# A first sequence with three homes and an order of its own, and the experts' lo parts on GpSimd

### What is the reference?

```python
x = x + xattn(layernorm(x), ctx, ctx, lens, Wq, Wk, Wv, Wo)
x = x + ffn(layernorm(x), ...)

def xattn(Q, K, V, valid_lens, Wq, Wk, Wv, Wo):
    q, k, v = heads(Q @ Wq), heads(K @ Wk), heads(V @ Wv)
    S = where(mask, q @ k.T / sqrt(32), -1e20)
    return merge(softmax(S) @ v) @ Wo

def ffn(h, ...):
    hidden = relu(h.mean(axis=1) @ gw1.T + gb1)
    top_vals, top_idx = top_k(hidden @ gw2.T + gb2, 2)
    gates = softmax(top_vals)
    # q, k, v and the output each: x @ Wm.T + sum_k gates[k] * ((x @ V[k].T) * S[k]) @ U[k].T + b
    q, k, v = svd_moe(h, "q") * 32 ** -0.5, svd_moe(h, "k"), svd_moe(h, "v")
    return svd_moe(merge(softmax(q @ k.T) @ v), "o")
```

### Which lines change?

The first sequence gets places of its own in the list for all its steps up to the gate and for most of its expert weights, and the times of all other steps are new too (`PERIOD` stays 2034). The first sequence's cross jobs use three homes for their stacks, `qsc` and the two slots of `qs`; the other sequences use `qsc`. The keys are split and stored in two halves, with two DMAs for each half instead of 32 for all, and lie in HBM in another layout. Values are stored and awaited tile by tile, and all but the first tile have later places. The loads of the query and value weights have semaphores of their own. The lo parts: ScalarE scales each side's rows a second time in place, and one GpSimd instruction subtracts both sides. Two constants' memsets go from GpSimd to VectorE.

```diff
+def home_of(b, i):
+    return i % 3 if b == 0 else 0
+
+def home_before(b, i):
+    if b == 0:
+        return (0, i - 3) if i >= 3 else None
+    return (b, i - 1) if i else (b - 1, DC - 1)
...
+        def cross_stack(b, i):
+            return (qsc[:], qs[:, 0], qs[:, 1])[home_of(b, i)]
...
-            def split_keys(step):
+            def split_keys(step, half):
                 for part, split in ((0, "k1_hi"), (1, "k1_lo")):
                     sp.wait_ge(split, sp.after(split, *step))
                     src = (K1_hi, K1_lo)[part]
-                    for h in range(H):
-                        at = h % HJ * DH
-                        queue.dma_start(k1_hbm[part, :, :, h, :], src[at:at + DH, h // HJ].bitcast(F32))\
-                             .then_inc(sems["k1_stored"], 16)
+                    queue.dma_start(k1_hbm[part, :, :, 4 * half:4 * half + 4, :],
+                                    src[:, :, 4 * half:4 * half + 4, :].bitcast(F32))\
+                         .then_inc(sems[f"k1_stored{half}"], 16)
...
                 for part in range(3):
-                    queue.dma_start(keys1[part * DH:(part + 1) * DH].rearrange("p c j k -> p (c j) k").bitcast(F32),
-                                    k1_hbm[part % 2, :, b]).then_inc(sems["keys1_loaded"], 16)
+                    queue.dma_start(keys1[part * DH:(part + 1) * DH].bitcast(F32),
+                                    k1_hbm[part % 2, :, :, b, :].rearrange("(j d) c k -> d c j k", d=DH))\
+                         .then_inc(sems["keys1_loaded"], 16)
...
             def q1_rows(step, b, i):
-                before = (b, i - 1) if i else (b - 1, DC - 1)
-                act.wait_ge("scoresT_full", act.after("scoresT_full", "csT", *before, HJ - 1))
+                before = home_before(b, i)
+                if before:
+                    act.wait_ge("scoresT_full", act.after("scoresT_full", "csT", *before, HJ - 1))
...
             def q1(step, b, i, dc):
-                pe.wait_ge("weights_loaded", 16 * 10)
+                pe.wait_ge("wq1_loaded", 16)
...
             def context_values(step, n):
                 first, end = CTX_TILES[n]
-                pe.wait_ge("context_loaded", 48)
+                pe.wait_ge("context_loaded", 32)
+                pe.wait_ge("wv1_loaded", 16)
...
             def uv_hi(step, b, p):
-                nc.scalar.activation(uv_stack[:, 0, :], UVS_sb[:, n, 0:D], ACT.Copy,
-                                     scale=gate_signed[0:UV_ROWS, b % 2, 0:1]).then_inc(sems["uv_rounded"], 1)
-                act.wait_ge("s_signed", act.after("s_signed", *step))
-                nc.scalar.activation(uv_stack[:, 1, :], UVS_sb[:, n, D:2 * D], ACT.Copy,
-                                     scale=s_signed[:, n, 0:1]).then_inc(sems["uv_rounded"], 1)
+                for side in range(2):
+                    rows = UVS_sb[:, n, side * D:(side + 1) * D]
+                    if side:
+                        act.wait_ge("s_signed", act.after("s_signed", *step))
+                    factor = s_signed[:, n] if side else gate_signed[0:UV_ROWS, b % 2]
+                    nc.scalar.activation(uv_stack[:, side, :], rows, ACT.Copy, scale=factor[:, 0:1])\
+                        .then_inc(sems["uv_rounded"], 1)
+                    act.wait_ge("uv_rounded", act.after("uv_rounded", *step, k=side + 1))
+                    nc.scalar.activation(rows, rows, ACT.Copy, scale=factor[:, 1:2]).then_inc(sems["uv_scaled"], 1)
...
-            def uv_lo(step, b, p):
-                n = UV_SLOT[b, p]
-                for side, factor in enumerate((gate_signed[0:UV_ROWS, b % 2, 1:2], s_signed[:, n, 1:2])):
-                    dve.wait_ge("uv_rounded", dve.after("uv_rounded", "uv_hi", b, p, k=side + 1))
-                    nc.vector.scalar_tensor_tensor(uv_stack[:, side, :], UVS_sb[:, n, side * D:(side + 1) * D], factor,
-                                                   uv_stack[:, side, :].bitcast(F32), ALU.mult, ALU.subtract)\
-                        .then_inc(sems["uv_split"], 1)
+            def uv_lo(step, b, p):
+                n = UV_SLOT[b, p]
+                pool.wait_ge("uv_scaled", pool.after("uv_scaled", "uv_hi", b, p))
+                nc.gpsimd.tensor_tensor(uv_stack[:].rearrange("p s n -> p (s n)"), UVS_sb[:, n, 0:2 * D],
+                                        uv_stack[:].rearrange("p s n -> p (s n)").bitcast(F32), ALU.subtract)\
+                    .then_inc(sems["uv_split"], 1)
```

The order of the first sequence, in short:

```diff
+    "context_values": {(0,): -4865, (1,): -943, (2,): 108, (3,): 229, (4,): 361},
+    "context_keys": {(0, 0): -3752, ..., (3, 1): -2140},
+    "split_keys": {(0,): -2652, (1,): -188},
+    "context_v": {(0,): -2623},
+    "context": {(0,): -1673},
+    "q1": {(0, 0, 0): -2131, ..., (0, 3, 3): -1227},
+    "csc": {(0, 0, 0): -1208, ..., (0, 3, 3): -428},
+    "csT": {(0, 0, 0): -897, ..., (0, 3, 3): -210},
+    "out1": {(0, 0, 0): -238, ..., (0, 3, 3): 28},
```

More of the change, by code:

```diff
@@ L86 @@
-    "shift": (1207, 1650, 2236, 2749),
-    "shift_move": (1227, 1732, 2288, 2827),
[5 rows of a table removed]
[L93 to L98, removed]
@@ L99 @@
-    "out2": (3308, 3325, 3345, 3345, 3431, 3460, 3470, 3475, 3502, 3545, 3564, 3585, 3627, 3629, 3641, 3679),
-    "residual2": (3360, 3534, 3617, 3683),
+    "context": (-1662,),
+    "context_v": (-1386,),
+    "load": (-2048,),
+    "stats": (-1957, -1953, -1951, -1933),
+    "deviation": (-1832, 72),
+    "normalize": (-1773, 115),
+    "xpose": (-1750, -1742, -1741, -1706, 126, 142, 158, 168),
+    "q1": (-1688, -1686, -1684, -1681, -1675, -1657, -1648, -1630, -972, -960, -956, -931, -779, -759, -739, -717),
@@ new lines @@
+    "q1_split": (-1672, -1496, -929, -670),
+    "q1_rows": (-1653, -1136, -889, -480),
+    "q1_stack": (-1550, -1127, -738, -371),
+    "pick": (295,),
+    "uv_load": (336, 365, 512, 2549),
+    "csc": (-1512, -1504, -1478, -1464, -1048, -1045, -1031, -1022, -738, -719, -712, -695, -347, -316, -307, -306),
+    "cross_shift": (-1371, -999, -635, -298),
+    "cross_shift_move": (-1330, -987, -629, -266),
+    "csT": (-1229, -1223, -1208, -1184, -950, -940, -925, -915, -555, -529, -499, -499, -192, -168, -150, -129),
@@ new lines @@
+    "cpv": (-1118, -682, -440, -78),
+    "cacc": (-1118, -648, -388, -75),
+    "cden": (-1068, -573, -404, -85),
+    "cinv": (-1062, -1052, -1047, -1034, -541, -495, -473, -416, -376, -375, -373, -369, -85, -82, -58, -36),
+    "wm_load": (173, 478, 228, 3140),
+    "cdivide": (-881, -345, -232, -51, -13, 8, 32),
+    "out1": (-248, -91, -65, -40, -55, -32, -28, 17, -22, -21, -11, 27, 24, 37, 37, 37),
+    "residual1": (-18, 54, 54, 60),
+    "residual_bias": (1848,),
+    "token_sums": (158, 159, 159, 180),
@@ new lines @@
+    "gate_hidden": (208,),
+    "gate_top": (224,),
+    "uv_hi": (359, 435, 610, 2992),
+    "uv_lo": (385, 440, 682, 3086),
+    "weff": (401, 401, 414, 433, 543, 548, 581, 582, 712, 736, 738, 789, 3253, 3337, 3374, 3382),
+    "qk": (446, 466, 476, 500, 588, 598, 630, 669, 1026, 1047, 1080, 1136, 1161, 1194, 1236, 1243, 1377, 1402, 1411,
+        1433, 1497, 1557, 1591, 1659, 2116, 2151, 2155, 2155, 2262, 2265, 2269, 2273),
+    "qk_split": (531, 686, 1226, 1251, 1433, 1696, 2239, 2325),
+    "qk_rows": (905, 778, 1284, 1354, 1784, 1729, 2255, 2338),
@@ new lines @@
+    "qk_stack": (1040, 874, 1349, 1391, 1786, 1785, 2379, 2395),
+    "v": (750, 847, 882, 888, 770, 811, 882, 901, 917, 922, 961, 972, 970, 998, 999, 1013),
+    "v_bias": (904, 907, 985, 1030),
[4 rows of a table added]
+    "shift": (1317, 1936, 2355, 2913),
+    "shift_move": (1365, 2002, 2377, 2975),
[5 rows of a table added]
+    "psum": (1569, 1599, 1637, 1688, 1694, 1741, 2133, 2139, 2234, 2261, 2340, 2354, 2533, 2550, 2615, 2754, 2778,
+        2793, 3157, 3163, 3277, 3286, 3295, 3330),
+    "accout": (2099, 2510, 3003, 3437),
+    "den": (1836, 2354, 2950, 3391),
@@ L101 @@
+    "inv": (1871, 1890, 1913, 1928, 2359, 2360, 2380, 2381, 2960, 2960, 2999, 3002, 3413, 3450, 3460, 3460),
+    "divide": (2139, 2893, 3348, 3508, 3520, 3571, 3602),
+    "out2": (3452, 3486, 3556, 3578, 3712, 3712, 3723, 3758, 3762, 3766, 3778, 3818, 3908, 3912, 3932, 3938),
+    "residual2": (3582, 3776, 3827, 3967),
 }
 OWN = {
-    "context_keys": {(0, 0): -3961, (0, 1): -3931, (1, 0): -3721, (1, 1): -3504, (2, 0): -3467, (2, 1): -3296,
-        (3, 0): -3147, (3, 1): -3130},
-    "split_keys": {(): -2174},
@@ L110 @@
[L110 to L116, removed]
[4 rows of a table removed]
+    "context_keys": {(0, 0): -3752, (0, 1): -3229, (1, 0): -3140, (1, 1): -3087, (2, 0): -3021, (2, 1): -2917,
+        (3, 0): -2789, (3, 1): -2140},
+    "split_keys": {(0,): -2652, (1,): -188},
@@ new lines @@
+    "context_values": {(0,): -4865, (1,): -943, (2,): 108, (3,): 229, (4,): 361},
+    "context": {(0,): -1673},
+    "context_v": {(0,): -2623},
+    "wm_load": {(7, 3): 21356, (0, 0): -196, (0, 1): 323, (0, 2): 684},
+    "uv_load": {(7, 3): 16883, (0, 0): 352, (0, 1): 355, (0, 2): 506},
```

(104 more changed lines are left out.)

104 lines of the change are left out of this document (32 added, 72 removed), and 40 rows, old and new, of tables (CALENDAR, OWN).

### What does the profiler show before the change?

The page is one execution under the profiler, slowest core; times in us unless marked ns, Lnnn a source line. Parts: engine busy times, 40 slices in busy tenths (PEclk is TensorE's granted clock), DMA queues, the critical chain, the costliest instruction groups (busy, mean ns, idle before and its releaser), DMA issues.

```text
span 1587.8 us, 17048 instructions
## 1 busy us (share of the span) xinstructions
PE 1436.1 (90%) x5624; PEld 707.8 (45%) x5624; DVE 1091.5 (69%) x1780; ACT 818.1 (52%) x1426; POOL 619.5 (39%) x381
## 2 busy tenths in 40 slices
PE   5667799989998999989998999899998999799877
PEld 3332444444544454444544454445544454345322
DVE  2223556787778877887778777887778777786542
ACT  0221445565556655556547555666456554645531
POOL 3001102452445444542345245544445244554553
PEclk9865899999999999999999999999999999899867
DMA  5512222251232431342235223243134222512110
GB/s 189 124 28 84 85 52 54 71 159 42 74 104 76 112 81 50 101 121 71 57 90 150 52 75 102 63 109 84 51 101 134 63 58 56 136 39 76 45 50 27
DMA packets 73311, 130.81 MB, mean 82 GB/s; under 512 B 22710, under 2 KB 25398, under 8 KB 70151
## 3 DMA queue, kind: packets, MB, share of 16 engines
q1 hardware_dynamic: 69127, 128.66, 30.5%
q10 hardware_dynamic: 4096, 1.06, 0.3%
HBM read 66.08 MB, written 12.21 MB: 49 GB/s over the span
## 4 chain that ended last, share of the span: by engine, by line
PE 72%; DVE 12%; DMA 5%; SPq 4%; ACT 4%; issue 2%; POOL 0%; ACTq 0%; DVEq 0%; POOLq 0%
PE pj L1009 36%; PE sc L1063 7%; PE scT L1091 7%; PE acc L1120 6%; PE sc L1052 4%; DVE uv_stack L938 4%; DVE negmax L840 2%; PE pj L1038 2%; PE pj L1129 2%; PE scT L1084 2%; PE pj L1100 2%; PE pj L1003 2%; PE pj L1108 2%; SPq L466 1%; SPq L517 1%
## 5 line engine op out<-in xcount | busy, mean ns | idle before, releaser
L736 ACT ACTIVATE probs<-scT 128x512 f32<-128x512 f32 x512 | 290.7, 594 | 382.9 <-PE scT L1091 377.2
L840 DVE TENSOR_REDUCE negmax<-sc 128x1 f32<-128x512 f32 x512 | 343.2, 684 | 141.4 <-PE sc L1063 139.8
L616 POOL TENSOR_TENSOR probs_sum<-probs_sum,probs 128x1024 f32<-128x1024 f32 x128 | 301.3, 2372 | 59.5 <-ACT probs L736 59.3
L612 POOL TENSOR_TENSOR probs_sum<-probs 128x1024 f32<-128x1024 f32 x64 | 155.2, 2431 | 373.4 <-ACT probs L736 373.4
L1063 PE MATMUL sc<-ks,qs 96*128 96x512 f32 x512 | 283.6, 572 | 13.4 <-DVE negmax L840 6.5
L1091 PE MATMUL scT<-qs,ks 99*128 99x512 f32 x512 | 280.0, 579 | 13.4 <-DMA qs<-shift 10.1
L1009 PE MATMUL pj<-XT,Wqk 128*128 128x512 f32 x512 | 264.0, 602 | 0.1
L867 DVE RECIPROCAL inv_sum<-pj 128x128 f32<-128x128 f32 x256 | 224.1, 919 | 56.2 <-PE pj L1129 37.1
L1063 PEld LDWEIGHTS sc<-ks,qs 96*128 96x128 f32 x512 | 99.8, 198 | 133.5 <-issue 92.0
L1091 PEld LDWEIGHTS scT<-qs,ks 99*128 99x128 f32 x512 | 99.0, 197 | 128.0 <-issue 66.6
L1120 PE MATMUL acc<-probs,V 128*32 128x512 f32 x1024 | 140.1, 632 | 0.0
(11 more groups left out here) (95 smaller groups left out, 1782.5 us busy)
## 6 DMA issues: line engine op xcount, KB each, us to landing
Wqk<-in_WmT SPq DMA_DIRECT2D x16, 1024.0 KB, 6.1
Wvo<-in_WmT SPq DMA_DIRECT2D x16, 1024.0 KB, 5.7
UVS_sb<-in_UVS SPq DMA_DIRECT2D x64, 192.8 KB, 3.4
X<-in_x SPq DMA_DIRECT2D x8, 1024.0 KB, 6.3
qsc<-stage_lo SPq DMA_DIRECT2D x128, 64.0 KB, 2.0
qsc<-qsc SPq DMA_DIRECT2D x32, 256.0 KB, 3.1
qs<-stage_lo SPq DMA_DIRECT2D x128, 64.0 KB, 2.0
qs<-qs SPq DMA_DIRECT2D x32, 256.0 KB, 3.1
```

The source lines that it names most:

```text
L612: nc.gpsimd.tensor_tensor(probs_sum[:, pair], probs[:, 0, pair], probs[:, 1, pair], ALU.add)\
L616: nc.gpsimd.tensor_tensor(probs_sum[:, pair], probs_sum[:, pair], probs[:, kt % 2, pair], ALU.add)\
L736: nc.scalar.activation(probs[:, kt % 2, jj, :], scT[:, ST[step], :], ACT.Exp, scale=SCALE)\
L840: nc.vector.tensor_reduce(negmax[:, 0, n:n + 1], sc[:, SC[step], :], AX.X, ALU.max, negate=True)\
```

### How fast was the old version?

| what | value |
|---|---|
| median of 3 runs | 1584.63 us |
| the profiled execution's own time | 1589.63 us |
| its span | 1587.8 us |
| busy: PE / DVE / ACT / POOL | 1436.1 / 1091.5 / 818.1 / 619.5 us |
| PE busy from 0 to 60 us | 44.04 us |
| PE busy from 60 to 160 us | 59.56 us, granted clock 0.50 to 0.76 |
| PE busy from 200 to 1400 us | 1142.2 us, granted clock 0.94 to 0.99 |
| PE waits for stores of `uv_stack` by VectorE, 200 to 1588 us | 16.6 us, 10 times |
| PE waits for `qsc<-qsc` transfers up to 180 us | 17.1 us, 3 times |

### What happened to the run time?

New time over old: 0.9577, so faster.

The changed kernel takes 1518.37 us, the median of 4 runs (1515.14 to 1519.12), against 1584.03 us (1581.59 to 1590.57, 4 runs) for the kernel before on the same chip. The ratio is 0.9577, with a 95% interval of 0.955 to 0.9605. The profiled execution has a span of 1513.4 us, against 1587.8 us. The ratio of the change gives 67 us.

The account below looks back on a forecast made before the run. TensorE was taken to bound the steady part, a chain of keys, stacks and turns the first sequence. From 1585 us, about 50 us gained, 3 us charged for lo parts, retiming 10 us either way: forecast 1535 us, range 1512 to 1560 us.

Parts of the forecast that it names:

- First cross scores at 58 us, 16 us earlier: First sequence: first cross scores at about 58 us instead of 73.7 us, a gain of some 16 us.
- TensorE's start: Front of the first sequence: TensorE begins with values whose weights load one weight later, about 3 us.
- the four stores and the earlier weights: First sequence: four key stores replace 32 and q1 no longer waits for all weights, for the 16 us gain.
- Four jobs in 40 us instead of 75: First sequence's cross attention: three homes remove three 8 us restacking pauses; about 40 us instead of 75.
- a warmer clock: First sequence's four cross jobs: beyond 24 us of restacking, overlap and a warmer clock help reach about 40 us.
- Lo parts: 3 us once, hidden else: Experts' stacks come about 3 us later, 5.2 against 2.3 us; usually behind attention, so 3 us charged for the first sequence.
- its 1628 us: Strongest way to slower, over the whole kernel: 1585 - 50 + 93 gives 1628 us.
- what the move takes from VectorE: Experts' rows: VectorE loses two subtractions of about 0.83 us; ScalarE gains two 0.71 us activations, GpSimd one 2.4 us instruction.
- The retimed rest: within 10 us either way: Retimed steps outside the other terms: allowed to give or cost 10 us.
- The way to slower, all 32 stacks exposing 3 us: Experts' stacks: all 32 expose their 3 us, giving 1628 us; slower by over 0.5% had a 4% chance.

### Why was the prediction right, and where it was not?

Forecast were 1535 us, with a range of 1512 to 1560 us; measured are 1518.37 us against 1584.03 us before, a ratio of 0.9577, or 67 us. The path was right in its larger part, the first sequence. The time fell 17 us below the forecast because the rest brought more than the forecast gave it.

**The main cause.** Most of the gain is the first sequence's new front: three homes for the cross stacks, with an order that lets the four jobs overlap. With one home and the shared order put back, and all else kept, the kernel took 1568.88 us (ratio 0.9872 against 0.9577): 47 of 67 us were gone. The kernel before with the new front alone took 1542.65 us (ratio 0.9694), 48 of 67 us.

**First cross scores at 58 us, 16 us earlier.** They came at 57.4 us instead of 73.7. TensorE's start moved from 16 to 19.1 us, as forecast. But this was counted as a gain of the four stores and the earlier weights, and the order has the larger share: with 32 stores back in the changed kernel the scores came at 62.5 us, so in the new order the stores make 5 of the 16 us, and with one home and the shared order, but four stores, they came at 66.1 us and the output products only 1.3 us earlier than before. What an earlier start is worth depends on the jobs behind it.

**Four jobs in 40 us instead of 75.** They took 42 us (57.4 to 99.4, from the first scores to the start of the last block of output products) instead of 75.6. The forecast called the end of that stretch the last output product; at 149.3 us the last block only starts, and it runs for 15.4 us before and 12.2 us after. The three pauses of 8 us for restacking are gone from the chain. The forecast also counted on a warmer clock, and there it gave little: TensorE, busy 36.5 of the 40 us from 60 to 100 us, was granted 0.68 and 0.64 of its full clock there and 1.00 only from 100 to 120 us; before, busy 59.6 of the 100 us from 60 to 160 us, it was granted 0.50 to 0.76. Product block to product block, the gain is 50 us (149.32 to 99.37), where about 50 were forecast; at the first sums over the tokens for the gate, right behind the second layer norm, it is 53.2 us.

**Lo parts: 3 us once, hidden else.** The latency was right: the first stack takes 5.3 us from ScalarE's first activation (137.8 us) to the end of GpSimd's instruction (143.1 us), against 2.3 us before (184.0 to 186.3 us). But TensorE doesn't wait for that first stack. From those first sums for the gate to the first expert product it is 24.6 us, and 22.9 us with the lo parts back on VectorE and the same order, so 1.7 us where 3 were charged. The one wait for a stack of GpSimd comes at the very last stack: 6.5 us, where it is 5.1 us with VectorE, 1.4 us more. (The forecast of 1535 us leaves these 3 us out of its own sum, 1585 - 50 + 3 = 1538, and so does its 1628 us.)

**The step that failed: what the move takes from VectorE, counted as two subtractions of about 0.83 us each and given no time in the sum.** 0.83 us is a median, and it hid the cost. In the kernel before these 64 subtractions are busy 93.5 us, not the 53 us of 64 medians (busy us, mean ns of one | idle before):

```profile
L938 DVE SCALAR_TENSOR_TENSOR uv_stack<-UVS_sb,s_signed,uv_stack 96x512 fp32r<-96x512 f32 x32 | 55.4, 1732 | 0.0
...
L938 DVE SCALAR_TENSOR_TENSOR uv_stack<-UVS_sb,gate_signed,uv_stack 96x512 fp32r<-96x512 f32 x32 | 38.1, 1190 | 4.6 <-ACT uv_stack L645 4.4
```

They last up to 2.85 us, and 0.64 and 0.73 us at the least. They are stretched while GpSimd adds probabilities. In the new order, with the additions cut to 32 of 512 columns, the subtractions took 0.74 and 0.77 us on average, none over 0.94 us, and the gap between lo parts on VectorE and on GpSimd fell from 47 to 13 us. The stretch alone decides nothing, though: in the old order the subtractions are stretched as well, and taking them from VectorE brought nothing.

**The retimed rest: within 10 us either way.** Order and move behind the front brought 18 us by the ratios (0.9694 against 0.9577), and 20 us without the new front (0.9872 against 1), outside that term. So the total stayed in the range because the range was wider than this term. It is neither the move alone nor the order alone. With the front in place and the places of the kernel before for all that follows it (the old order), the lo parts on GpSimd gave 1543.67 us and on VectorE 1542.65 us, no difference. In the new order with the lo parts on VectorE it was 1570.0 us, 29 us slower than the old order (0.9876 against 0.9694). Only together do they gain. The waits show it: TensorE waits 16 us for stacks in the old order, whoever makes them; in the new order it waits 6.5 us if GpSimd makes them, all at the last stack, and 36.7 us if VectorE does. That the loss with VectorE in the new order needs GpSimd's long additions beside it is shown for its larger part, by the short additions; the 13 us that stay were not taken apart. Short additions in the old order were not tested. The order's single moves weren't either.

**The way to slower, all 32 stacks exposing 3 us.** It did not come: 31 of the 32 stacks were not waited for by TensorE's products in the changed kernel. In the old order 16 waits for them made 15.8 us, but VectorE's stacks made 16.4 us there.

**What was lost on the way.** In the old order 10 of the front's 53 us are given back between the first and the last sums over the tokens for the gate (1196.1 against 1186.2 us, one profiled execution each), and the tail gives 2 us. The forecast named no such loss, and its cause stays open; in the changed kernel the new order with GpSimd's lo parts more than makes up for it (1172.5 us in the same stretch).

### What carries over to other kernels?

Where a first or last iteration has nothing to overlap with, look at it by itself: a buffer that is rewritten between steps and hides well in the steady part can cost something each time there (8 us here), and idle buffers of a later stage can serve as its copies, if the order of the steps is changed too. Read minimum, median and mean of a group together: a mean twice the minimum was here the mark of another engine holding this one, and a cost taken from the median missed it. When work moves to an engine with another latency, time the order with it; here order and move are worth 18 us together, and nothing or a loss of 29 us one by one.

### What did the runs show of the hardware?

A VectorE instruction with two inputs in SBUF can be held while GpSimd adds two tensors in SBUF. Tiny ones show it best: the gate's product of two numbers a partition, `g<-stack_rows_sb,g`, in the changed kernel and then with GpSimd's additions of the probabilities cut to 32 of 512 columns (busy us, mean ns | idle before):

```profile
L1017 DVE TENSOR_TENSOR g<-stack_rows_sb,g 128x2 f32<-128x2 f32 x8 | 13.9, 1742 | 0.3
```

```profile
L1017 DVE TENSOR_TENSOR g<-stack_rows_sb,g 128x2 f32<-128x2 f32 x8 | 1.3, 161 | 0.3
```

An instruction of 0.16 us takes 1.74 us on average, eleven times as long, with GpSimd's full additions beside it. Instructions that read a single tensor don't: the row maxima from PSUM take 684 ns in both, and the sums over the tokens, which read SBUF, 681 ns in both. Nor do those with one input in SBUF and one in PSUM: `Wqk<-pj,Wqk` takes 686 and 685 ns. One case stays open: in the kernel before, `vareps<-meanvar`, which reads one small tensor in SBUF, took 758 ns on average and 170 ns in the changed kernel. The Trainium skill, page "SBUF — State Buffer", section "Who interferes with whom", says that a VectorE instruction with two SBUF inputs contends with a GpSimd instruction that reads SBUF, that the ports they share are an exclusive lock, and that the order of issue decides who blocks. The trace agrees: a subtraction of 0.74 us took 2.82 us beside additions of 2.37 us. GpSimd's additions, in turn, took 2.37 and 2.43 us on average with those 64 subtractions beside them and 2.37 us without, so VectorE paid nearly all.

Cutting GpSimd's additions to 32 of 512 columns brought 31 us, though TensorE waited for their results for 2.6 us only. The waits that fell with them are those for VectorE's row maxima, from 27.6 to 6.5 us. The traces show what was in the way: the gate. At the second sequence's gate GpSimd runs three additions, three of VectorE's small steps on the gate's numbers last 1.2 to 2.3 us each instead of 0.16 us, and the row maximum behind them comes late (start us, us; the wait in brackets):

```profile
270.31 6.97 POOL L679 TENSOR_TENSOR probs_sum<-probs_sum,probs 128x1024 f32<-128x1024 f32 x3
```

```profile
271.06 1.61 DVE L1010 TENSOR_TENSOR g<-top 128x1 f32<-128x1 f32 x1
...
273.76 1.24 DVE L1015 TENSOR_TENSOR g<-g 128x1 f32<-128x1 f32 x1
275.03 2.27 DVE L1017 TENSOR_TENSOR g<-stack_rows_sb,g 128x2 f32<-128x2 f32 x1
```

```profile
278.54 0.53 PE L1147 MATMUL sc<-ks,qs 96*128 96x512 f32 x1 [4.21 <-DVE negmax L928]
```

With short additions the last of these steps takes 0.16 us, and TensorE's wait at the same place is 1.00 us:

```profile
273.18 0.16 DVE L1017 TENSOR_TENSOR g<-stack_rows_sb,g 128x2 f32<-128x2 f32 x1
```

```profile
274.58 0.50 PE L1147 MATMUL sc<-ks,qs 96*128 96x512 f32 x1 [1.00 <-DVE negmax L928]
```

There are six such waits of 4.2 us, and with short additions no wait for a row maximum is over 1.0 us, so about 19 of the 31 us lie here. The kernel before has six waits of 4.2 us at the same work, there for `stage_lo`, and neither the move nor the new order took them away. Whether the hold on VectorE makes the other 12 us too was not tested.
